# A graph-attention layer on one core: the steps of layer norm shared between VectorE and GpSimd, and the program orders laid out anew

### Which function is being tuned?

```python
normed = _layernorm(hidden, g1, b1)      # (x - mu) * rsqrt(var + 1e-5) * g + b
q, k, v = heads(normed @ Wq + bq), heads(normed @ Wk + bk), heads(normed @ Wv + bv)
logits = einsum('bhnd,bhmd->bhnm', q, k) / sqrt(32) + (2 * adj - 1)
weights = softmax(logits) * (0.25 + 0.75 * adj)
weights = weights / maximum(weights.sum(-1, keepdims=True), 1e-6)
hidden = hidden + (weights @ v) @ Wo + bo
h2 = _layernorm(hidden, g2, b2)
return hidden + gelu(h2 @ Wf1 + bf1) @ Wf2 + bf2
```

### What was edited?

GpSimd keeps only the power of layer norm's steps. The sum of variance and epsilon, and the offset, minus mean times reciprocal deviation, are steps of VectorE; minus_mean is no longer stored. Of the eight h_lo remainders of a unit, VectorE takes numbers 0, 1, 2, 5 and 7 and GpSimd 3, 4 and 6; before, GpSimd had all eight. Both a_lo remainders of a unit are GpSimd's; before, VectorE had one. The three ticks of VectorE, reciprocals of a constant, leave the loop. The product that folds an offset into the first feed-forward bias is cut into four parts, put between other steps of the opening. The order of steps on every engine, and the flex bank of many of them, is new in opening, loop and closing; what is computed stays.

```diff
@@ GpSimd @@
             def inv_std(k, u):
-                pool.tensor_tensor(minus_mean[k][:, :], mv[k][:, :, 0], minus_one[:, :], ALU.mult)
-                pool.tensor_tensor(var_eps[k][:, :], mv[k][:, :, 1], eps[:, :], ALU.add).then_inc(eps_added[k], 1)
-                pool.wait_ge(eps_added[k], u + 1)
-                pool.tensor_tensor(rstd[k][:, :], var_eps[k][:, :], minus_half[:, :], ALU.pow)\
-                    .then_inc(rstd_ready[k], 1)
-                pool.wait_ge(rstd_ready[k], u + 1)
-                pool.tensor_tensor(offset[k][:, :], minus_mean[k][:, :], rstd[k][:, :], ALU.mult)\
-                    .then_inc(offset_ready[k], 1)
+                pool.tensor_tensor(rstd[k][:, :], var_eps[k][:, :], minus_half[:, :], ALU.pow).then_inc(rstd_ready[k], 1)
...
             def iteration(i):
...
-                pool.wait_ge(h_hi_ready, i * 8 - 47)
-                h_lo_part(i - 6, 0)
...
-                pool.wait_ge(h_hi_ready, i * 8 - 40)
-                h_lo_part(i - 6, 7)
+                att_lo(i - 6, 0)
...
+                att_lo(i - 6, 1)
+                add_bias(0, i - 5)
+                h_lo_part(i - 7, 3)
+                pool.wait_ge(h_hi_ready, i * 8 - 51)
+                h_lo_part(i - 7, 4)
+                pool.wait_ge(h_hi_ready, i * 8 - 49)
+                h_lo_part(i - 7, 6)
+                norm_lo(0, i - 4, 1)
+                pool.wait_ge(eps_added[1], i - 5)
                 inv_std(1, i - 6)
@@ TensorE, opening @@
-            def shift_in_ff1_bias():
+            def shift_in_ff1_bias(part):
...
-                qk_piece(0, 3, flex[2])
+                qk_piece(0, 3, flex[0])
+                shift_in_ff1_bias(0)
                 pe.wait_ge(qk_hi, 4)
                 rough_logits(0, 0)
@@ VectorE @@
+            def add_eps(k, u):
+                dve.tensor_tensor(var_eps[k][:, :], mv[k][:, :, 1], eps[:, :], ALU.add).then_inc(eps_added[k], 1)
+
+            def offset_of(k, u):
+                dve.scalar_tensor_tensor(offset[k][:, :], mv[k][:, :, 0], -1.0, rstd[k][:, :], ALU.mult, ALU.mult)\
+                    .then_inc(offset_ready[k], 1)
...
             def iteration(i):
...
+                dve.wait_ge(h_hi_ready, i * 8 - 55)
+                h_lo_part(i - 7, 0)
...
-                att_lo(i - 6, 1)
...
+                h_lo_part(i - 7, 2)
+                norm_lo(0, i - 4, 0)
+                dve.wait_ge(rstd_ready[0], i - 2)
+                offset_of(0, i - 3)
+                h_lo_part(i - 7, 1)
...
-                tick()
...
+                h_lo_part(i - 7, 5)
...
+                h_lo_part(i - 7, 7)
...
+                add_eps(1, i - 6)
```

More of the change, by code:

```diff
@@ L326, in opening @@
                 norm_T(1, 2, 1)
+                store(0, 1)
+                store(1, 0)
                 sp.wait_ge(att_T_hi, 7)
@@ L884, in closing @@
                 att_lo(13, 0)
+                p_lo_part(13, 3)
+                pool.wait_ge(norm_hi_ready[0], 30)
+                norm_lo(0, 15, 1)
+                pool.wait_ge(att_T_hi, 28)
+                pool.wait_ge(aT_ready[1], 432)
+                att_lo(13, 1)
+                add_bias(0, 14)
                 h_lo_part(12, 3)
@@ L1250, in opening @@
                 norm_hi(1, 1, 1)
+                act.wait_ge(qk, 14)
+                qk_hi_part(3, 1, flex[2])
+                p_hi_part(2, 1)
+                normalise(0, 4, 1)
+                act.wait_ge(qk, 15)
+                qk_hi_part(3, 2, flex[0])
+                exp_of(2, 2)
+                act.wait_ge(qk, 16)
+                qk_hi_part(3, 3, flex[2])
+                val_hi_part(2, 1)
                 act.wait_ge(logit_moved, 12)
@@ L1766, in closing @@
                 p_hi_part(13, 3)
+                act.wait_ge(att_ready, 54)
+                att_hi(13, 0)
+                act.wait_ge(qk, 59)
+                qk_hi_part(14, 2, flex[1])
+                act.wait_ge(qk, 60)
+                qk_hi_part(14, 3, flex[0])
+                norm_hi(0, 15, 0)
                 act.wait_ge(ff1_done, 97)
-                gelu(12, 0, flex[0])
+                gelu(12, 0, flex[2])
+                act.wait_ge(gelu_done, 97)
+                h_hi_part(12, 0)
@@ L1824, in closing @@
+                normalise(1, 13, 0)
+                act.wait_ge(normed[1], 27)
+                norm_hi(1, 13, 0)
+                exp_of(14, 1)
+                normalise(1, 13, 1)
+                act.wait_ge(logit_moved, 59)
+                exp_of(14, 2)
+                act.wait_ge(normed[1], 28)
+                norm_hi(1, 13, 1)
+                val_hi_part(14, 1)
                 act.wait_ge(p_ready, 58)
                 p_hi_part(14, 1)
-                act.wait_ge(qk, 61)
-                qk_hi_part(15, 0, flex[1])
@@ L2186, in opening @@
                 logits(0, 1)
+                pe.wait_ge(val_sum, 1)
+                pe.wait_ge(nT_ready[0][1], 16)
+                pe.wait_ge(nT_ready[0][0], 16)
+                qk_piece(1, 0, flex[2])
                 pe.wait_ge(f1_bias_ready, 1)
-                pe.wait_ge(p_lo_ready, 1)
+                pe.wait_ge(val_lo, 1)
                 mix_values(0, 0)
-                qk_piece(1, 1, flex[0])
-                pe.wait_ge(val_sum, 3)
-                qk_piece(1, 2, flex[1])
+                qk_piece(1, 1, flex[1])
+                qk_piece(1, 2, flex[0])
+                pe.wait_ge(qk_lo, 5)
+                qk_piece(1, 3, flex[2])
                 pe.wait_ge(att_ready, 1)
@@ L2231, in opening @@
+                pe.wait_ge(nT_ready[0][0], 32)
+                qk_piece(2, 0, flex[0])
+                pe.wait_ge(resid_done, 2)
+                qk_piece(2, 1, flex[1])
+                pe.wait_ge(val_sum, 4)
+                qk_piece(2, 2, flex[2])
                 pe.wait_ge(p_lo_ready, 5)
                 mix_values(1, 0)
-                pe.wait_ge(qk_lo, 9)
-                qk_piece(2, 2, flex[0])
-                qk_piece(2, 3, flex[1])
+                pe.wait_ge(att_ready, 5)
+                mix_values(1, 1)
@@ new lines, in opening @@
+                project(1, 1, flex[2])
+                pe.wait_ge(resid_done, 3)
+                pe.wait_ge(h_lo_pool, 1)
+                ff2_piece(0, 0, 0, flex[0])
+                pe.wait_ge(resid_done, 4)
+                val_piece(2, 1, flex[2])
+                pe.wait_ge(shift_rows_ready, 6)
+                logits(2, 1)
+                pe.wait_ge(h_lo_ready, 5)
+                pe.wait_ge(h_lo_pool, 3)
+                ff2_piece(0, 0, 1, flex[0])
+                ff2_piece(0, 0, 2, flex[0])
@@ L2309, in opening @@
-                pe.wait_ge(att_ready, 9)
+                pe.wait_ge(qk_lo, 14)
+                qk_piece(3, 3, flex[2])
+                ff2_piece(0, 1, 2, flex[1])
+                pe.wait_ge(qk_lo, 15)
+                pe.wait_ge(nT_ready[1][0], 16)
+                pe.wait_ge(nT_ready[1][1], 16)
+                ff1_piece(1, 0, flex[0])
+                ff2_piece(0, 1, 3, flex[1])
                 pe.wait_ge(p_lo_ready, 10)
@@ L2382, in opening @@
                 pe.wait_ge(out_ready, 4)
+                qk_piece(4, 1, flex[0])
                 qk_piece(4, 2, flex[1])
                 pe.wait_ge(qk_lo, 17)
-                qk_piece(4, 3, flex[0])
+                qk_piece(4, 3, flex[2])
+                pe.wait_ge(qk_lo, 18)
+                pe.wait_ge(nT_ready[1][0], 32)
+                pe.wait_ge(nT_ready[1][1], 32)
+                ff1_piece(2, 0, flex[0])
                 pe.wait_ge(att_ready, 14)
@@ new lines, in opening @@
+                ff2_piece(2, 1, 0, flex[0])
+                ff2_piece(2, 1, 1, flex[0])
+                ff2_piece(2, 1, 2, flex[0])
+                ff2_piece(2, 1, 3, flex[0])
+                pe.wait_ge(nT_ready[0][0], 80)
+                pe.wait_ge(nT_ready[0][1], 80)
+                qk_piece(5, 0, flex[2])
+                pe.wait_ge(val_lo, 9)
+                mix_values(4, 0)
+                pe.wait_ge(out_ready, 6)
+                qk_piece(5, 1, flex[0])
+                qk_piece(5, 2, flex[1])
@@ new lines, in opening @@
+                pe.wait_ge(att_ready, 17)
+                mix_values(4, 1)
+                pe.wait_ge(qk_lo, 21)
+                qk_piece(5, 3, flex[2])
+                pe.wait_ge(qk_lo, 22)
+                pe.wait_ge(nT_ready[1][0], 48)
+                pe.wait_ge(nT_ready[1][1], 48)
+                ff1_piece(3, 0, flex[0])
+                pe.wait_ge(att_ready, 18)
+                pe.wait_ge(val_lo, 10)
+                mix_values(4, 2)
+                pe.wait_ge(qk_hi, 24)
+                rough_logits(5, 0)
@@ L2472, in iteration @@
+                pe.wait_ge(qk_lo, 23)
+                ff1_piece(3, 1, flex[1])
+            def iteration(i):
+                pe.wait_ge(qk_lo, i * 4 - 16)
                 ff1_piece(i - 7, 2, flex[2])
@@ new lines, in iteration @@
+                qk_piece(i - 4, 1, flex[0])
+                qk_piece(i - 4, 2, flex[1])
+                pe.wait_ge(att_ready, i * 4 - 19)
```

(103 more changed lines are left out.)

3194 lines of the change are left out of this document (1537 added, 1657 removed).

### What does the profiler show before the change?

The page is one execution under the profiler, slowest core; times in us unless marked ns, Lnnn a source line. Parts: engine busy times, 40 slices in busy tenths (PEclk is TensorE's granted clock), DMA queues, the critical chain, the costliest instruction groups (busy, mean ns, idle before and its releaser), DMA issues.

```text
span 666.5 us, 19894 instructions
## 1 busy us (share of the span) xinstructions
PE 633.8 (95%) x8228; PEld 443.7 (67%) x8228; DVE 498.1 (75%) x878; ACT 530.5 (80%) x841; POOL 516.8 (78%) x424
## 2 busy tenths in 40 slices
PE   5887799999999999999999999899999999999997
PEld 4654467576767758576776858576676767668655
DVE  5888897687888878788878888678787767767310
ACT  5677789788898889889898888888896798778661
POOL 2476689979888797988879797785978966786943
PEclk9987899999999999999999999999999999999999
DMA  8515042233342432323243333336502324311230
GB/s 214 173 50 112 1 81 65 62 84 95 91 64 73 95 77 50 79 75 75 71 94 79 73 68 79 56 73 81 97 18 48 65 48 84 55 41 33 64 95 32
DMA packets 129340, 49.52 MB, mean 74 GB/s; under 512 B 102016, under 2 KB 129024, under 8 KB 129280
## 3 DMA queue, kind: packets, MB, share of 16 engines
q1 hardware_dynamic: 128464, 47.87, 33.6%
q10 hardware_dynamic: 816, 0.79, 0.4%
HBM read 16.13 MB, written 8.39 MB: 37 GB/s over the span
## 4 chain that ended last, share of the span: by engine, by line
PE 49%; POOL 23%; issue 11%; ACT 8%; DMA 4%; DVE 3%; SPq 2%; POOLq 0%; DVEq 0%; ACTq 0%
PE flex L2028 27%; PE flex L2146 12%; POOL h_lo L580 7%; POOL p_lo L568 5%; PE mixed L2028 3%; POOL rstd L549 3%; POOL v_lo L563 2%; POOL minus_mean L546 2%; ACT nrm L1002 2%; PE logit L2106 2%; DMA nT_lo<-n_lo 2%; POOL hid L558 1%; POOL var_eps L547 1%; DMA aT_lo<-a_lo 1%; PE mixed L2016 1%
## 5 line engine op out<-in xcount | busy, mean ns | idle before, releaser
L568 POOL TENSOR_TENSOR p_lo<-p,p_hi 128x1024 f16<-128x1024 f32 x64 | 139.0, 2173 | 68.4 <-ACT p_hi L1037 68.2
L580 POOL TENSOR_TENSOR h_lo<-h,h_hi 128x512 f16<-128x512 f32 x128 | 147.8, 1174 | 39.2 <-ACT h_hi L1047 35.4
L2146 PE MATMUL flex<-wf_hi,h_hi 128*128 128x256 f16 x512 | 139.7, 273 | 1.2 <-ACT h L1043 0.8
L2146 PE MATMUL flex<-wf_hi,h_lo 128*128 128x256 f16 x512 | 139.5, 273 | 0.0
L2146 PE MATMUL flex<-wf_lo,h_hi 128*128 128x256 f16 x512 | 139.5, 273 | 0.0
L1043 ACT ACTIVATE h<-flex,bias_folded 128x512 f32<-128x512 f32 x128 | 87.5, 686 | 38.1 <-PE flex L2028 30.7
L2028 PE MATMUL flex<-nT_hi,wf_hi 128*128 128x512 f16 x256 | 97.2, 380 | 4.0 <-DMA nT_lo<-n_lo 3.6
L2028 PE MATMUL flex<-nT_hi,wf_lo 128*128 128x512 f16 x256 | 97.0, 379 | 0.0
L2028 PE MATMUL flex<-nT_lo,wf_hi 128*128 128x512 f16 x256 | 97.0, 379 | 0.0
L3043 DVE TENSOR_TENSOR p<-e,weight 128x1024 f32<-128x1024 f32 x64 | 84.2, 1331 | 3.7 <-ACT e L1034 3.6
L3038 DVE TENSOR_TENSOR e<-logit,adjT 128x1024 f32<-128x1024 f32 x64 | 76.6, 1214 | 9.8 <-PE logit L2106 9.2
(11 more groups left out here) (123 smaller groups left out, 1619.9 us busy)
## 6 DMA issues: line engine op xcount, KB each, us to landing
hid<-in_x SPq DMA_DIRECT2D x16, 512.0 KB, 4.0
out<-hid SPq DMA_DIRECT2D x32, 256.0 KB, 2.3
adj_sb<-in_adj SPq DMA_DIRECT2D x16, 256.0 KB, 3.0
h_hi<-in_L_gnn_Wf SPq DMA_DIRECT2D x1, 1024.0 KB, 8.9
h_lo<-in_L_gnn_Wf SPq DMA_DIRECT2D x1, 1024.0 KB, 11.2
aT_hi<-a_hi SPq DMA_TRANSPOSE x32, 2.4
aT_lo<-a_lo SPq DMA_TRANSPOSE x32, 2.4
nT_lo<-n_lo SPq DMA_TRANSPOSE x30, 3.1
```

What stands on the lines that cost most here:

```text
L568: pool.tensor_tensor(p_lo[s][:, :], p32[s][:, :], p_hi[s][:, :], ALU.subtract).then_inc(p_lo_ready, 1)
L580: pool.tensor_tensor(h_lo[:, f, :], h32[:, f % 4, :], h_hi[:, f, :], ALU.subtract).then_inc(h_lo_pool, 1)
L2146: mm = pe.matmul(dst[:, jj * D:(jj + 1) * D], lhs, rhs, start=(f == 0 and n == 0), stop=(f == FC - 1 and n == 2))
```

### What were the times without the change?

| what | before |
|---|---|
| device time, median of 3 | 665.72 us |
| the profiled execution: its own time, its span | 668.27 us, 666.5 us |
| TensorE matmul busy | 633.8 us, 95% |
| ScalarE busy | 530.5 us, 80% |
| GpSimd busy | 516.8 us, 78% |
| VectorE busy | 498.1 us, 75% |
| mean granted clock of TensorE | 0.986 |

### Faster or slower?

The kernel now needs 2.4% more time.

The changed kernel takes 683.3 us (median of 4 runs, 681.79 to 685.99). The kernel before took 665.55 us beside it (664.8 to 667.16). The ratio is 1.0237, 95% interval 1.0199 to 1.0275: the change costs about 17.7 us.

What follows compares the result with a forecast made beforehand. The prediction took TensorE to bound the kernel through the middle, with gains only at the ends: 665.7 - 6 (ends) + 2.5 (new waits on VectorE) = 662.2, rounded to 662 us, 8 times in 10 between 653 and 674.

Steps and rivals of the forecast that it cites:

- The middle is bounded by TensorE and a shorter layer-norm chain buys nothing there: From 250 to 450 us: TensorE's matmuls cover 198.14 of 200 us, so a shorter layer-norm chain buys almost nothing.
- Five h_lo remainders of 0.95 us each take VectorE from 82% to 91% busy and hide under TensorE, at 2.5 us of new waits: Over the loop: VectorE takes five h_lo at an estimated 0.95 us, mostly hidden under TensorE; about 2.5 us of new waits.
- the 3.5 of the forecast: In a unit of 38 us: VectorE's work was to grow by about 3.5 us, net of one a_lo and three clock ticks.
- The way named to the other side: Loop: at 1.23 us per remainder, VectorE about 95% busy, TensorE waits 0.7 us in 15 units, 676 us; slower overall: 0.32.
- A third of some 20 us at the ends comes back, minus 6 us: At the program's ends: fewer gaps and an earlier full clock win back a third of roughly 20 us, minus 6 us.
- The forecast's 5.7 us behind 640 us: From 640 us on: TensorE misses 5.7 us, counted among what can be won at the ends.
- GpSimd loses cheap steps, of 0.58 us, and little of it lies on the path: Each unit: GpSimd loses minus_mean (0.58 us), var_eps, offset and five h_lo, some 7 us less a_lo, little on the path.

### Why was the prediction wrong?

The forecast was 662 us; the kernel took 683.3 us, 17.7 us more than before. The main cause is that TensorE stands still for VectorE at the two ends of the program: over the profiled execution its waits for VectorE grew from 6.7 to 18.2 us, while the span grew by 15.5 us. The change adds steps to VectorE's fixed queue there and places steps ahead of more urgent ones. Two parts of the change show by themselves that this costs time. The kernel before with the epsilon and offset steps of the opening put on VectorE, and nothing else changed, took 674.8 us beside 666.0, 8.8 us more, and TensorE waited 13.5 us for VectorE. The kernel before with the two feed-forward weights split as early as in the changed one took 671.4 us beside 666.1, 5.4 us more, and TensorE waited 11.6 us for VectorE. The two may not be added up into an account of the 17.7: the first loses between 90 and 140 us, the changed kernel mostly by 60 us. A second cause stands in the traces, and no run isolates it: TensorE's own new order does the value products later, the transposing DMAs of the next unit wait for these, and TensorE's waits for DMA grew from 12.8 to 16.7 us.

- **The middle is bounded by TensorE and a shorter layer-norm chain buys nothing there.** Right. From 250 to 450 us TensorE was busy 198.14 of 200 us before and 199.96 after.
- **Five h_lo remainders of 0.95 us each take VectorE from 82% to 91% busy and hide under TensorE, at 2.5 us of new waits.** Right in kind, with the load sized too high. An h_lo took 0.84 us in the mean, VectorE came from 163.40 to 171.58 of 200 us (86%), which is 1.6 us in a unit of 38 us and not the 3.5 of the forecast, and the lag behind the kernel before grew by 1.5 us at most in nine units. The way named to the other side, TensorE waiting 0.7 us a unit for an overloaded VectorE, is refuted with it.
- **A third of some 20 us at the ends comes back, minus 6 us.** This is the step that failed, in sign. In the first 100 us TensorE missed 6.4 us more than before and lost, by an estimate from the granted clock, about 5 us more to a lower clock; in the last 42 us it missed 2.3 us more. I took the ends for places where a new order can only fill gaps, and never asked what sets those gaps. For the most part it is VectorE: the first maximum stood behind a weight remainder and statistics of a later unit (TensorE waited 3.75 us, 2.27 of them for the maximum itself), the first adjacency sum behind a 3.41 us weight remainder. For another part it is TensorE's own order: unit 1's transposes were issued at 41.77 and 43.21 us, behind a value product that was done by 26.95 us in the kernel before, and TensorE waited 2.38 us for them. (The forecast's 5.7 us behind 640 us also counts 0.5 us that lie past the end of the span.)
- **GpSimd loses cheap steps, of 0.58 us, and little of it lies on the path.** The price was read on the wrong engine. The offset costs VectorE 0.16 us by itself and 0.64 us in the mean of 32, because it stands still beside GpSimd's steps: 2.29 us at 19.5 us, beside a bias step of 2.34 us. With that bias step held back, the offset took 0.16 us, and the next unit's maximum came 3.4 us earlier. In the tail the same thing took the last h_lo from 0.69 to 2.81 us; with the bias step moved ahead TensorE's gap there fell from 3.00 to 0.88 us.

What repair could not do bounds the claim. With VectorE's urgent steps first, the bias steps moved, two banks for the first transposes and TensorE's value products beside the first maximum again, the changed kernel took 679.3 us beside 666.1; without the two weight remainders as well, 676.0 beside 666.0. Those remainders taken away from the changed kernel alone moved it only to 682.5. So about 7.7 of the 17.7 us were won back by order, VectorE's and TensorE's together, and by relief of VectorE; the other 10 are not put down to single steps. In that last version TensorE still waited 11.9 us for VectorE and 16.4 us for DMA, 3.00 us of it for unit 2's transposed input. What TensorE's order costs alone, and what giving the epsilon and offset steps back to GpSimd within the changed order would win, no run tells.

### What carries over to other kernels?

Before steps are moved to an engine that is less busy in the mean, look at the stretches in which TensorE waits: if that engine releases it there, an added step can come out of TensorE's time, however much slack the loop has. Sum TensorE's waits by the engine that ends them, before and after. In a fixed queue ask of every step who waits for what stands behind it; here, moving late steps back moved the gap on, to the next urgent step. Ask the same of TensorE's own steps: DMAs can wait for them. A short step of two inputs on VectorE must be priced beside GpSimd's long steps, not by itself.

### What did the runs show of the hardware?

A VectorE step of four columns, 0.16 us by itself, ended with the GpSimd step beside which it began: 2.29 us beside a bias step of 2.34 us, 2.08 us beside a p_lo of 2.19 us. Remainders of weights did the same: wo_lo went from 0.69 to 2.79 us beside a bias step of 2.35 us. Steps with one input in PSUM did not: qT kept 0.74 us in the mean of 32.

The opening's gaps came with a lower clock. From 31 to 52 us of the changed kernel the granted clock was 0.64, 0.61 and 0.50 in three stretches of 7 us, against 0.56, 1.00 and 1.00 in the kernel before; ahead of it TensorE's matmuls had covered 3.64 of 7 us, against 6.29. A clock of 0.50 is a stretch wholly at the lower of its two levels, 1.2 of 2.4 GHz.
